# Gated delta layer: order of the first Gram parts, of v times beta, and unread products on TensorE

## The diff under test

GpSimd's seven products of the decays (`suf`, `pre`) move from between its silu products to behind them, the product of v and beta waits for the four third parts, ScalarE's first-part copies stand ahead of sigmoids 22 and 23, and TensorE issues 46 unread products after the last Gram block and 5 ahead of the first spread.

```diff
                 if m == 12:
                     plink(pool.tensor_tensor(mid, a1x[:, :, 1], a1x[:, :, 2], ALU.mult))
-                if m == 13:
-                    plink(pool.tensor_copy(suf[:, :, 2], a1x[:, :, 3]))
-                if m == 14:
-                    plink(pool.tensor_tensor(suf[:, :, 1], a1x[:, :, 2], a1x[:, :, 3], ALU.mult))
-                if m == 15:
-                    plink(pool.tensor_tensor(suf[:, :, 0], a1x[:, :, 1], suf[:, :, 1], ALU.mult))
-                if m == 16:
-                    plink(pool.tensor_copy(pre[:, :, 4], cumx[:, :, 0, 4]))
-                if m == 17:
-                    plink(pool.tensor_tensor(pre[:, :, 8], pre[:, :, 4], cumx[:, :, 1, 4], ALU.mult))
-                if m == 18:
-                    plink(pool.tensor_tensor(pre[:, :, 12], pre[:, :, 8], cumx[:, :, 2, 4], ALU.mult))
-                if m == 19:
-                    plink(pool.tensor_tensor(pre[:, :, 16], pre[:, :, 12], cumx[:, :, 3, 4], ALU.mult))
             pool.wait_ge(s["a1_silu"], 24)
...
             plink(pool.memset(inv[0][:, :, :, :], 0.0))
             pool.memset(inv[0][:, :, :, 0:16:5], 1.0).then_inc(s["a1_blank"], 1)
+            plink(pool.tensor_copy(suf[:, :, 2], a1x[:, :, 3]))
+            plink(pool.tensor_tensor(suf[:, :, 1], a1x[:, :, 2], a1x[:, :, 3], ALU.mult))
+            plink(pool.tensor_tensor(suf[:, :, 0], a1x[:, :, 1], suf[:, :, 1], ALU.mult))
+            plink(pool.tensor_copy(pre[:, :, 4], cumx[:, :, 0, 4]))
+            for k in (1, 2, 3):
+                plink(pool.tensor_tensor(pre[:, :, 4 * k + 4], pre[:, :, 4 * k], cumx[:, :, k, 4], ALU.mult))
             pool.wait_ge(s["a1_beta"], 1)
+            pool.wait_ge(s["a1_g3"], 4)
             pool.tensor_tensor(vb[:, :, :, :], vb[:, :, :, :], nb[:, :, None, :].to_broadcast([P, B, 8, P]), ALU.mult
                                ).then_inc(s["a1_vb"], 1)
...
                 if name == "v" and i == 6:
                     gram(7)
 
+            pe.wait_ge(s["a1_conv"], 20)
+            fill(46, 4)
...
             def spread_gram(g):
-                pe.wait_ge(s[read[g % 2]], g // 2 + 1)
                 if g == 0:
                     pe.wait_ge(s["x_ready"], 2)
+                    fill(5, 6)
+                pe.wait_ge(s[read[g % 2]], g // 2 + 1)
...
-            sigmoid(22)
-            sigmoid(23)
-
             for x in range(4):
                 b, hp = divmod(x, 2)
                 act.wait_ge(s["a1_gram"], b + 1)
                 act.activation(Gp[:, 2 * b:2 * b + 2, :, 0, 8 * hp:8 * hp + 8],
                                banks[:, x, :].rearrange("p (c h nt) -> p c nt h", c=2, h=8), ACT.Copy
                                ).then_inc(s["a1_g1"], 1)
+            sigmoid(22)
+            sigmoid(23)
```

## What the kernel has to compute

```python
q, k, v = (silu(causal_conv4(x @ W.T)) for W in (Wq, Wk, Wv))   # 16 heads x 64
alpha = sigmoid(x @ Wa.T + ba)            # decay of each channel of v
beta  = sigmoid(x @ Wb.T + bb)            # one number for each head
for t in range(T):                        # state S: 64 x 64 for each head
    S = alpha[t] * S
    S = S + k[t] outer (beta[t] * (v[t] - S k[t]))
    o[t] = S q[t]
y = (layernorm(o) * sigmoid(x @ Wg.T)) @ Wo.T
```

## The kernel as it stood

| what | value |
|---|---|
| time, median of 3 runs | 531.47 us (531.01 to 532.33) |
| the profiled execution: its own time | 534.42 us |
| the profiled execution: span | 532.6 us |
| mean granted clock of TensorE | 0.784 of full speed |
| TensorE busy | 414.1 us (78%) |
| VectorE busy | 411.3 us (77%) |
| ScalarE busy | 182.2 us (34%) |
| GpSimd busy | 169.5 us (32%) |
| the stretch of the change | about 274 to 318 us |

### Profiler output for the unedited kernel

One profiled execution on the slowest core, in us unless ns is written; L12 is line 12 of the kernel. 1 busy time (PEld: TensorE's weight loads), 2 busy tenths in 40 slices (PEclk: granted clock), 3 DMA queues, 4 the chain that ended last, 5 costly groups with the idle time before them and its releaser, 6 DMA issues.

```text
span 532.6 us, 11963 instructions
## 1 busy us (share of the span) xinstructions
PE 414.1 (78%) x5031; PEld 255.9 (48%) x5031; DVE 411.3 (77%) x888; ACT 182.2 (34%) x351; POOL 169.5 (32%) x207
## 2 busy tenths in 40 slices
PE   4868999999987887897962891639887696959873
PEld 2623555555434433375751450526655464545651
DVE  5746899999158776436997459899899999999846
ACT  2501777777710111317964244121311203110101
POOL 4870030000000000002899626751573295052000
PEclk9968999999989998898995555555555755558988
DMA  6999930000090000000000000000000000000000
GB/s 229 285 273 257 209 102 2 1 3 2 9 386 3 1 1 1 0 1 0 4 3 1 0 2 0 2 1 1 2 1 3 2 2 1 2 2 0 1 0 10
DMA packets 8286, 24.09 MB, mean 45 GB/s; under 512 B 650, under 2 KB 2826, under 8 KB 7850
## 3 DMA queue, kind: packets, MB, share of 16 engines
q1 hardware_dynamic: 7386, 20.20, 12.3%
q10 hardware_dynamic: 848, 3.15, 2.5%
HBM read 16.53 MB, written 6.82 MB: 44 GB/s over the span
## 4 chain that ended last, share of the span: by engine, by line
DVE 44%; PE 36%; issue 6%; ACT 5%; DMA 4%; POOL 4%; SPq 0%; ACTq 0%; POOLq 0%; DVEq 0%
PE banks L690 6%; PE banks L676 6%; DMA k_parts_dram<-arena 4%; DVE arena L302 3%; PE banks L652 3%; DVE Qf L1720 3%; DVE wqk L1723 3%; DVE u1T L1705 3%; PE banks L927 2%; PE banks L838 2%; DVE arena L1727 2%; DVE arena L1627 1%; PE banks L940 1%; PE banks L853 1%; DVE attT L1706 1%
## 5 line engine op out<-in xcount | busy, mean ns | idle before, releaser
L1379 DVE TENSOR_REDUCE mx<-banks 128x2 f32<-128x1024 f32 x64 | 77.1, 1222 | 20.8 <-PE banks L652 19.8
L1147 ACT ACTIVATE PT<-banks 128x512 f32<-128x512 f32 x128 | 69.6, 595 | 44.0 <-PE banks L676 23.7
L704 PE MATMUL banks<-identb 128*128 128x512 bf16 x249 | 58.3, 387 | 0.0
L496 POOL TENSOR_TENSOR ctxT<-arena 128x256 f32<-128x256 f32 x16 | 11.6, 731 | 104.3 <-ACT arena L1204 103.6
L676 PE MATMUL banks<-Qst,arena 128*128 128x256 bf16 x256 | 40.4, 276 | 2.2 <-ACT PT L1147 1.9
L690 PE MATMUL banks<-PT,arena 128*32 128x128 f32 x1024 | 41.6, 280 | 0.1
L704 PEld LDWEIGHTS banks<-identb 128*128 128x128 bf16 x249 | 24.5, 100 | 28.0 <-issue 3.4
L1627 DVE SCALAR_TENSOR_TENSOR arena<-banks,wa1s,arena 128x254 f32<-128x254 f32 (+2 forms) x72 | 30.8, 474 | 3.6 <-ACT arena L1233 2.8
L690 PEld LDWEIGHTS banks<-PT,arena 128*32 128x32 f32 x1024 | 24.2, 110 | 14.8 <-issue 14.3
L652 PE MATMUL banks<-arena,Qst 64*128 64x512 bf16 x128 | 25.6, 397 | 4.5 <-DMA arena<-k_parts_dram 4.5
L1015 PE MATMUL banks<-cst,early 128*128 128x128 f32 x28 | 7.7, 432 | 27.2 <-DVE early L1714 27.2
(11 more groups left out here) (376 smaller groups left out, 930.8 us busy)
## 6 DMA issues: line engine op xcount, KB each, us to landing
arena<-k_parts_dram ACTq DMA_DIRECT2D x3, 768.0 KB
arena<-k_parts_dram SPq DMA_DIRECT2D x3, 768.0 KB
ctxT<-ctxT_dram SPq DMA_DIRECT2D x4, 512.0 KB, 6.8
arena<-ctx_dram SPq DMA_DIRECT2D x1, 2048.0 KB, 7.6
arena<-w_a_dram SPq DMA_DIRECT2D x1, 2048.0 KB, 12.1
k_parts_dram<-arena SPq DMA_DIRECT2D x2, 768.0 KB, 4.6
k_parts_dram<-arena SPq DMA_DIRECT2D x3, 512.0 KB, 6.4
k_parts_dram<-arena SPq DMA_DIRECT2D x1, 1536.0 KB, 16.5
```

Of the source, the lines that this page charges most:

```text
L704: pe.matmul(banks[:, bank, :].rearrange("p (n q) -> p n q", n=4), identb[:, :], identb[:, None, :].to_broadcast([P, 4, P]), start=True, st ...
L1147: act.activation(PT[:, n % 4, :], banks[:, 4 + n % 2, :], ACT.Exp).then_inc(s["probs"], 1)
L1379: dve.tensor_reduce(mx[:, m // 8, 2 * (m % 8):2 * (m % 8) + 2], banks[:, 2 * (m % 2):2 * (m % 2) + 2, :], AX_X, ALU.max).then_inc(s["max_r ...
```

## Measured

The kernel now needs 2.2% less time.

| | before | after |
|---|---|---|
| time, median of 4 runs | 531.90 us (531.01 to 532.78) | 520.01 us (519.41 to 522.21) |
| ratio after / before | | 0.9777 (95%: 0.9758 to 0.9797) |
| the profiled execution: its own time | 534.42 us | 519.41 us |
| the profiled execution: span | 532.6 us | 517.6 us |
| mean granted clock of TensorE | 0.784 | 0.83 |

The kernel is 11.9 us faster. The spans differ by 15.0 us, but 1.3 us of that is already there ahead of the stretch: the addition to X behind the last convolution tap starts at 281.97 before and at 280.66 after. So where times of two kernels are compared, that addition is the zero point. From the recurrence's start to the end every profiled execution lasts 208.0 or 210.0 us, to within 0.1 us.

A forecast was written before the change was run, and what follows sets the result against it. Bounds: the wait for the third Gram part, then TensorE alone at half clock through turns and spreads. 531.5 us less 13.9 (5.8 earlier spread, 8.1 clock) plus 1 for GpSimd gave about 518.5 us, 80% range 513 to 527.

The forecast's parts named there:

- The reading of the clock before: TensorE before the change: clock falls to 0.5 in its idle time after 277 and stays there through the spread.
- An earlier first spread: Start of the first spread, at 295.32 before: about 5.8 us earlier, with third parts ending near 288.
- The reason given for the earlier first parts: Seven small products leave GpSimd ahead of the last silus, so VectorE's convolutions, ending 282.05, limit; first parts at about 280.3 to 282.3.
- A full clock through the spread: TensorE's turns and spreads with the clock held: 20.6 us become an allowed 12.5 us, 8.1 us saved.
- The allowance over plain halving: Turns and spreads: 12.5 us allowed instead of 10.3, citing ScalarE's about 0.66 us per step against TensorE's 0.76.
- The forecast's 16 times 1.52 us: Spread before: 0.98 us for eight transposes and 0.54 us for a spread, 16 times, from 295.32 to about 315.9.
- The charge for GpSimd: Behind the spread: GpSimd starts block weights about 4 us after it ends, had 7 us of idle; 1 us charged.
- The way to the other side: Clock falls before the unread products, turns delayed to about 295, half-clock spread, GpSimd adds 3 us: 534 us; slower 0.05.
- the two halves: First spread about 5.8 us earlier, and 8.1 us saved in turns and spreads with the clock held; together 13.9 us.
- Its price of 0.38 us for an unread product at half clock: In the 534 us case, unread products on TensorE take 0.38 us each after the clock falls, instead of 0.22 us.

## Looking back

### Why the prediction was right, and which of its steps missed

The main cause of the 11.9 us is that TensorE reaches the 16 turns and spreads of the Gram parts at full clock and without a long wait ahead of them. It needs two things at once: unread products that keep TensorE busy while the parts are made, and no long GpSimd product (v times beta) on top of VectorE's last third part. With the unread products alone the kernel took 533.2 us against 532.9 us before; with everything but them 528.5 us; with both together and nothing else of the change 520.3 us, as much as the whole change (520.0 us), because its other two edits nearly cancel: ScalarE's earlier copies gain 1.7 us and the moved small products cost 2.1 us.

- **The reading of the clock before missed a stretch.** The prediction let the clock fall after 277 and stay at 0.50 through the spread. It fell, but it was back at 1.00 from 293 to 295, while TensorE waited, and fell again (0.75 in the microsecond from 295 to 296, then 0.50) as the first spread began at 295.32 behind a wait of 3.84 us. This second fall is why unread products alone gain nothing: they take away only the first. The change removed both, but the prediction counted on this without having seen that the wait also costs the clock.
- **An earlier first spread.** Forecast 5.8 us; measured 5.3 us, from the common point in front of the stretch, VectorE's addition to X (13.35 to 8.08 us). Of this, 3.9 us come with v times beta behind the third parts and the unread products, 1.7 us with ScalarE's earlier copies, and the moved small products take 0.3 us away. The part that it was read from, a third part of 4.74 us beside GpSimd's 4.95 us product, was right: starting the product ahead of the last two third parts made these two last 5.80 us instead of 2.38 us. The Trainium skill, "SBUF — State Buffer", section "SBUF: two separate sides", says that VectorE's instructions with two SBUF inputs and GpSimd's instructions that read SBUF take a shared pair of ports in turn, each for its whole length. By that rule a third part that starts behind the product waits for its end, and the trace agrees: 4.74 us before, 0.69 us with the product behind it.
- **The reason given for the earlier first parts missed.** The prediction let the seven small products make room on GpSimd so that the convolutions, no longer the silus, set the start, and saw no GpSimd product beside the last third part. With the small products put back into the silu loop the first spread came at 7.79 us instead of 8.08 us, not later. What freed the parts from the silus was the new place of ScalarE's copies: before, they stood behind a sigmoid that had waited 1.00 us for a silu (283.25); now they run ahead of the last two sigmoids, and VectorE's own work up to the addition to X sets the start. That is worth 1.7 us. The small products behind the silus lay beside the last two third parts, which lasted 0.86 and 1.53 us instead of 0.68 us each. Whether room on GpSimd helps with the copies in their old place was not tried.
- **A full clock through the spread.** Forecast 8.1 us, from 20.6 to 12.5 us; measured 8.6 us, from 20.6 to 12.0 us over the stretch of the forecast, and from 21.45 to 12.89 us with VectorE's last rows. The allowance over plain halving (10.3 us) was needed, but not for the reason given, ScalarE's 0.66 us a step. TensorE alone remained the chain, and its own step did not halve: eight transposes went from 0.98 to 0.56 us and a spread from 0.54 to 0.32 us, 0.88 us together against the 0.76 us of halving. That the size came out is in part luck. The forecast's 16 times 1.52 us would also be 24.3 us and not 20.6 us: three of the 16 groups are turned ahead of the first spread, so only 13 steps have both parts.
- **The charge for GpSimd was mis-sized.** Forecast 1 us, because GpSimd would be late with its block weights; measured 1.9 us, and by another way. GpSimd did begin its memsets for the block weights 3.0 us after the last spread instead of 0.1 us, but this cost nothing: it still idled 5.7 us ahead of its first block product (7.0 us before). But its 3.7 us product of the decays, moved back by the small products, and the memset behind it ran beside the start of VectorE's inversion, where two copies lasted 2.81 and 1.57 us instead of 1.66 and 0.87 us. With the small products back in the loop the inversion took 6.1 us and the kernel 517.4 us, 2.6 us less than the whole change. The forecast judged GpSimd's lateness by its own slack, not by what it would run beside.
- **The way to the other side.** It was told as a clock that falls ahead of the unread products. That did not come about: the unread products began at 1.00 and took 10.10 us. But the half clock in the spread did, wherever TensorE waited 3.8 or 3.9 us just ahead of it: 533.2 us with the unread products alone, 528.7 us with v times beta early. The prediction did not name this wait as what the two halves depend on. Its price of 0.38 us for an unread product at half clock is also too low: in the kernel before they start 0.22 us apart at full clock and 0.43 us apart at half, and 0.38 us is how long one of them lasts at full clock.

The sum of 13.9 us saved and 1 us lost gave 518.5 us; 5.3 and 8.6 us saved and 1.9 us lost give the measured 11.9 us and 520.0 us. Not tried: a number of unread products other than 46 and 5, the 46 without the 5, and v times beta behind the third parts as the only edit of the kernel before.

### What to carry to other kernels

Unread products that held TensorE's clock were worth nothing here while a wait of 3.88 us stood right behind them. So look at the clock of every stretch up to the critical product, since it can be lost more than once, remove the wait that ends in that product, fill the idle time ahead of it, and measure the two together and apart. When work is moved on GpSimd, check not only that it is done in time but which VectorE instructions it will then lie beside. Two moves of this change did opposite things: one took a product of 4.95 us off the third parts, the other pushed one of 3.7 us onto the inversion.

### What the runs showed of the hardware

- TensorE being busy did not always bring the clock back. Without the unread products it was shown as busy in every microsecond from 290 to 310, with turns and spreads, and the granted clock stayed at 0.50. In the kernel before, 24 turns from 288.75 to 291.48 were TensorE's only work since 277, and the clock was at 1.00 from 293 to 295. Why one raised it and the other did not stays open.
- What TensorE did before the clock fell: it fell about 1.4 us after the end of the last Gram block, both in the kernel before (idle since 277.02) and without the unread products. Near the end of waits of 3.84, 3.88 and 3.78 us the clock was still at 1.00, and the fall came within a microsecond of the first spread's start (in the kernel before, with the unread products alone, and with v times beta early). An idle time of 1.71 us behind the 46 unread products passed without a fall.
- VectorE's copies from SBUF to SBUF at the start of the inversion ended 0.2 us after a GpSimd memset beside them: 318.43 behind one that ended at 318.24 before the change, 306.38 behind 306.18 in the changed kernel, and 303.65 behind 303.46 with the small products back. That the memset held them was not tried apart. A third part, which has two inputs, showed no such thing: in the kernel before the one of 287.92 lasted 0.68 us beside a memset of 286.69 to 288.49, as long as the next one.
